# Last layer unit of a hyperbolic transformer block: earlier unread matmuls, dot products between the steps of two norm chains, another place for four squares, and new job tables

## What was changed

Four things.

1. The unread matmuls ahead of the last unit's transposes are 40, not 24, and begin when the factor `a` of the first addition is ready, not when the four centred rows are.
2. Two norm chains of the last unit (`u2_norm`, `end_norm`) are written out, with dot products between their first steps: three in the first, two in the second. ScalarE squares the four rows of `u2` before it copies the first transposes.
3. The squares of the first norm write to four rows of `mods` that nothing reads any more, so ScalarE no longer waits for the store of `u2`.
4. The job tables and the set of jobs in spare banks (`IN_SPARE`) are new throughout: the same jobs in a partly different order.

```diff
-BUSY_BEFORE_Y, BUSY_BEFORE_U2T, BUSY_BEFORE_ADA = 10, 24, 40
+BUSY_BEFORE_Y, BUSY_BEFORE_U2T, BUSY_BEFORE_ADA = 10, 40, 40
 PE_AT = {
-    HEAD: "ada.0 ada.1 ada.2 ada.3 uT.0 za.0 zv.0 zb.0 uT.1 foldT.0 ada.4 foldT.1 za.1 foldT.2 foldT.3 zv.1"
-        " zb.1 foldF.0 uT.2 ada.5 za.2 zv.2 zb.2 uT.3 foldP.0",
-    1: "foldF.1", 4: "| za.3", 6: "zv.3", 8: "zb.3 |", 10: "|", 12: "|", 14: "| |", 17: "|", 18: "|",
+    HEAD: "ada.0 ada.1 ada.2 ada.3 uT.0 za.0 zv.0 zb.0 uT.1 foldT.0 ada.4 ada.5 za.1 zv.1 zb.1 uT.2 foldT.1"
+        " foldT.2 za.2 foldT.3 zv.2 foldF.0 zb.2 uT.3",
+    1: "foldP.0", 2: "foldF.1", 5: "za.3 zv.3", 7: "zb.3", 9: "| |", 10: "|", 12: "|", 14: "| |", 17: "| |",
...
@@ ScalarE, last_unit
-                    act.wait_ge(stored, 16 * n)
                     for t in range(UT):
                         drained(act, "y", 2 * n + t)
                         square(y_sb[:, t], gz[:, t], s1[:, t:t + 1])
                         act.wait_ge(gy_ready, 2 * n + t + 1)
-                        square(x1[:, t], u2[:, t], s2[:, t:t + 1]).then_inc(ysq_ready, 1)
+                        square(x1[:, t], mods[:, 0, G1 + t], s2[:, t:t + 1]).then_inc(ysq_ready, 1)
...
                     u2_square(0)
                     u2_square(1)
-                    copy(tTs[n][:, 0:2].rearrange("p t k m -> p (t k m)"), "u2T", 2 * n)
                     u2_square(2)
                     u2_square(3)
+                    copy(tTs[n][:, 0:2].rearrange("p t k m -> p (t k m)"), "u2T", 2 * n)
@@ TensorE
                     if n == 2 * LU:
-                        pe.wait_ge(centred_ready, UT * (n // 2 + 1))
+                        pe.wait_ge(a_ready, 2 * LU + 1)
                         keep_busy(bank, BUSY_BEFORE_U2T)
@@ VectorE, last_unit
+                def clip_beside(r, n2, t, first, second, third):
+                    step(ts(n2, n2, EPS2, ALU.max), first)
+                    step(ts(r.bitcast(I32), n2.bitcast(I32), -0.5, ALU.mult, float(0x5F1FFFF9), ALU.add), second)
+                    step(tt(t, r, r, ALU.mult), third)
+                    link(stt(t, t, -RSQRT[1], n2, ALU.mult, ALU.mult))
...
                 u2_dot(0)
                 bank, freed = full(dve, "u2T", 2 * n + 1)
                 dve.tensor_copy(tTs[n][:, 2:4].rearrange("p t k m -> p (t k m)"), bank).then_inc(freed, 1)
-                u2_dot(1)
-                u2_dot(2)
-                u2_dot(3, dots_ready)
-                token_step(work, "u2_norm", n)
+                dve.wait_ge(u2sq_ready, UT * (n + 1))
+                clip_beside(r2, usq2, clip2_t, lambda: u2_dot(1), lambda: u2_dot(2), lambda: u2_dot(3, dots_ready))
+                link(ts(r2, r2, A, ALU.mult, 1.0, ALU.min))
...
-                for t in range(UT):
+                def z_dot(t, done=None):
                     dve.wait_ge(gy_ready, 2 * n + UT + t + 1)
-                    dot(gz[:, t], x1[:, t], s3[:, t:t + 1], dots_ready if t == UT - 1 else None)
-                token_step(work, "end_norm", n)
+                    dot(gz[:, t], x1[:, t], s3[:, t:t + 1], done)
+                z_dot(0)
+                z_dot(1)
+                dve.wait_ge(ysq_ready, UT * (2 * n + 2))
+                clip_beside(rs12, s12, ts12, lambda: z_dot(2), lambda: z_dot(3, dots_ready), None)
+                mark(ts(r_, r_, A, ALU.mult, 1.0, ALU.min))
```

More of the change, by code:

```diff
@@ L148 @@
 ACT_AT = {
-    HEAD: "ada.0 ada.1 u_first.0 uT.0 u_rest.0 split.0 uT.1 foldT.0 foldT.1 foldT.2 foldT.3 ada.2 ada.3 split.1"
[4 rows of a table removed]
+    HEAD: "ada.0 ada.1 u_first.0 uT.0 u_rest.0 split.0 uT.1 ada.2 ada.3 ada.4 ada.5 foldT.0 split.1 uT.2"
[4 rows of a table added]
     255: "end_tanh.2 last_unit.3",
@@ L171 @@
 SP_ORDER = (
-    "qT.0 qT.1 kT.0 kT.1 qT.2 qT.3 kT.2 kT.3 kT.4 kT.5 qT.4 qT.5 qT.6 kT.6 kT.7 qT.7 qT.8 qT.9 kT.8 kT.9"
-    " kT.10 kT.11 qT.10 qT.11 kT.12 kT.13 qT.12 qT.13 kT.14 kT.15 qT.14 qT.15 end_tanh.0 end_tanh.1"
+    "qT.0 kT.0 kT.1 qT.1 qT.2 qT.3 kT.2 kT.3 qT.4 qT.5 kT.4 kT.5 kT.6 kT.7 qT.6 qT.7 qT.8 kT.8 kT.9 qT.9"
+    " kT.10 kT.11 qT.10 qT.11 kT.12 qT.12 qT.13 kT.13 kT.14 kT.15 qT.14 qT.15 end_tanh.0 end_tanh.1"
     " end_tanh.2 last_unit.3")
@@ L227 @@
 IN_SPARE = frozenset(words(
-    "ada.0 ada.1 ada.2 ada.4 ada.5 ffF.0 ffF.2 ffF.5 ffG.4 foldF.0 foldF.1 foldT.1 foldT.3 u2T.2 u2T.3"
-    " u2T.7 uT.1 uT.2 uT.5 uT.6 y.2 y.4 y.7 y.8 za.2 za.3 za.4 za.5 za.6 za.7 zb.0 zb.4 zb.6 zv.1"))
+    "ada.0 ada.1 ada.2 ada.3 ffF.0 ffF.2 ffG.4 foldB.0 foldF.1 foldT.0 foldT.1 u2T.0 u2T.1 u2T.2 u2T.3"
+    " uT.0 uT.4 uT.5 uT.6 uT.7 y.0 y.3 y.4 y.7 y.9 za.0 za.1 za.2 za.3 za.4 za.5 za.6 za.7 zb.0 zb.3 zb.6"
+    " zv.0"))
 def bank_plan():
@@ L1140, in u2_dot @@
                     dot(u2[:, t], fg_row[:, D:2 * D], d2[:, t:t + 1], done)
+                def clip_beside(r, n2, t, first, second, third):
[3 more added lines that the diff above has]
+                    link(stt(t, t, -RSQRT[1], n2, ALU.mult, ALU.mult))
+                    link(stt(r, t, RSQRT[0], r, ALU.add, ALU.mult))
+                    link(tt(t, r, r, ALU.mult))
+                    link(stt(t, t, 64 / 9, n2, ALU.mult, ALU.mult))
+                    link(stt(t, t, -10 / 3, t, ALU.add, ALU.mult))
+                    link(stt(r, t, 5.0, r, ALU.add, ALU.mult))
                 u2_dot(0)
@@ L1144, in last_unit @@
                 dve.tensor_copy(tTs[n][:, 2:4].rearrange("p t k m -> p (t k m)"), bank).then_inc(freed, 1)
-                u2_dot(1)
-                u2_dot(2)
-                u2_dot(3, dots_ready)
-                token_step(work, "u2_norm", n)
+                dve.wait_ge(u2sq_ready, UT * (n + 1))
+                clip_beside(r2, usq2, clip2_t, lambda: u2_dot(1), lambda: u2_dot(2), lambda: u2_dot(3, dots_ready))
+                link(ts(r2, r2, A, ALU.mult, 1.0, ALU.min))
+                dve.wait_ge(dots_ready, 3 * n + 2)
+                mark(tt(d2, d2, r2, ALU.mult))
+                link(tt(r22, r2, r2, ALU.mult))
+                link(ts(d2, d2, 2.0, ALU.mult, b1_n2, ALU.add))
                 for half in range(2):
@@ L1170, in last_unit @@
                     tt(gz[:, t], y_sb[:, t], mods[:, b, G2], ALU.mult).then_inc(gy_ready, 1)
-                for t in range(UT):
+                def z_dot(t, done=None):
                     dve.wait_ge(gy_ready, 2 * n + UT + t + 1)
-                    dot(gz[:, t], x1[:, t], s3[:, t:t + 1], dots_ready if t == UT - 1 else None)
-                token_step(work, "end_norm", n)
+                    dot(gz[:, t], x1[:, t], s3[:, t:t + 1], done)
[4 more added lines that the diff above has]
+                mark(ts(r_, r_, A, ALU.mult, 1.0, ALU.min))
+                link(tt(n_, s2, r_s2, ALU.mult))
+                tt(tanh_in, n_, r_, ALU.mult).then_inc(norm_ready, 1)
                 token_step(work, "end_tanh", n)
```

## The program it belongs to

```python
ada = t_emb @ w_ada + b_ada
sh_msa, sc_msa, g_msa, sh_mlp, sc_mlp, g_mlp = jnp.split(ada, 6, axis=-1)
xn = layer_norm(logmap0(x));  xm = expmap0(xn * (1 + sc_msa) + sh_msa)
q, k, v = (_to_heads(plin(xm, w, b)) for w, b in ...)       # plin: expmap0(logmap0(x) @ w + b)
attn = softmax(einsum(logmap0(q), logmap0(k)) / sqrt(16));  out_h = expmap0(attn @ logmap0(v))
attn_out = plin(_from_heads(out_h), w_o, b_o)
x = mobius_add(x, expmap0(g_msa * logmap0(attn_out)));  residual = x
xn = layer_norm(logmap0(x));  xm = expmap0(xn * (1 + sc_mlp) + sh_mlp)
ff = plin(plin(xm, w_f1, b_f1), w_f2, b_f2)
return x_in + mobius_add(residual, expmap0(g_mlp * logmap0(ff)))
# _norm(x) = sqrt(sum(x*x)).clip(1e-7);  logmap0(x) = arctanh(clip(n)) * x / n;  expmap0(v) = tanh(n) * v / n
# mobius_add needs, for each row, sum(x*x), sum(y*y), sum(x*y)
```

## Where the time went without the edit

| what | us |
|---|---|
| median of 3 runs | 402.24 |
| the profiled execution, its own time | 400.6 |
| its span | 398.8 |
| busy: TensorE, VectorE, ScalarE, GpSimd | 347.8, 310.2, 288.2, 75.6 |
| last sums of the last attention unit end | 341.2 |
| first exponential begins | 56.1 |
| granted TensorE clock, 350 to 360, 360 to 370, 370 to 380, 380 to 390 us | 0.67, 0.55, 0.97, 0.84 |
| two linked 128x4 steps of the norm chain, start to start (375.40, 375.60) | 0.20 |
| two dot products of 128x256, start to start (387.44, 387.78) | 0.34 |
| ScalarE's wait ahead of the first square of the last unit, for the store of the rows before | 9.58 |

### Its profile

How to read it: one execution, slowest core, us unless ns; L and a number is a source line. 1 busy time by engine, 2 the same in 40 slices (tenths; PEclk the granted TensorE clock), 3 DMA queues, 4 the chain that set the end, 5 groups by cost and what they waited for, 6 DMA issues and landing times.

```text
span 398.8 us, 6475 instructions
## 1 busy us (share of the span) xinstructions
PE 347.8 (87%) x2144; PEld 134.2 (34%) x2144; DVE 310.2 (78%) x1076; ACT 288.2 (72%) x408; POOL 75.6 (19%) x201
## 2 busy tenths in 40 slices
PE   8999999989989999999989989999998989632750
PEld 5356665113222342234412211441411262211540
DVE  4879979964878878998897839677848867779796
ACT  1252348999997969979899999979999949141231
POOL 2032202221010002323215040233131242200000
PEclk9999999999999999999999999999999999965985
DMA  8940550550060520400007100000100000000001
GB/s 282 366 158 7 98 107 2 107 105 2 0 107 1 101 8 2 87 19 2 0 2 99 61 2 1 2 2 0 54 1 2 0 1 2 39 14 2 0 0 53
DMA packets 37779, 18.91 MB, mean 47 GB/s; under 512 B 34545, under 2 KB 34801, under 8 KB 37490
## 3 DMA queue, kind: packets, MB, share of 16 engines
q1 hardware_dynamic: 36592, 16.78, 17.9%
q10 hardware_dynamic: 1154, 1.72, 1.4%
HBM read 8.01 MB, written 2.10 MB: 25 GB/s over the span
## 4 chain that ended last, share of the span: by engine, by line
PE 43%; DVE 23%; ACT 22%; issue 9%; POOL 1%; DVEq 0%; POOLq 0%; ACTq 0%
ACT probs L709 15%; PE acc_ps L899 8%; PE acc_ps L772 8%; PE sc_ps L772 7%; ACT w_sb L709 6%; PE sc_ps L883 6%; DVE small L1449 3%; PE sc_ps L804 3%; DVE small L1441 3%; DVE proj L1449 2%; PE sc_ps L795 2%; PE sc_ps L827 2%; PE sc_ps L787 2%; DVE qT L1449 2%; PE sc_ps L800 2%
## 5 line engine op out<-in xcount | busy, mean ns | idle before, releaser
L709 ACT ACTIVATE probs<-sc_ps 128x1024 f32<-128x1024 f32 x192 | 183.6, 1045 | 12.0 <-PE sc_ps L883 11.2
L899 PE MATMUL acc_ps<-probs,v 128*17 128x512 f32 x768 | 98.2, 597 | 0.6 <-ACT probs L709 0.2
L883 PE MATMUL sc_ps<-qT,kT 64*128 64x512 f16 x512 | 84.7, 383 | 12.9 <-ACT probs L709 8.0
L709 ACT ACTIVATE w_sb<-sc_ps 128x1024 f32<-128x1024 f32 x64 | 63.6, 1048 | 12.2 <-PE sc_ps L883 11.9
L883 PEld LDWEIGHTS sc_ps<-qT,kT 64*128 64x128 f16 x512 | 20.0, 93 | 122.3 <-ACT probs L709 74.1
L1441 POOL TENSOR_TENSOR small<-small 128x4 f32<-128x4 f32 (+2 forms) x113 | 45.5, 412 | 58.8 <-DVE small L1441 33.1
L1445 POOL TENSOR_SCALAR small<-small 128x4 f32<-128x4 f32 (+3 forms) x40 | 10.9, 272 | 157.7 <-DVE small L943 69.5
L899 PE MATMUL acc_ps<-w_sb,v 128*17 128x512 f32 x256 | 33.6, 597 | 0.5 <-ACT w_sb L709 0.5
L1449 DVE SCALAR_TENSOR_TENSOR small<-small 128x4 f32<-128x4 f32 (+3 forms) x156 | 29.7, 194 | 4.9
L899 PEld LDWEIGHTS acc_ps<-probs,v 128*17 128x17 f32 x768 | 15.0, 95 | 36.7 <-issue 28.9
L772 PE MATMUL acc_ps<-wqkv_sb,proj 128*128 128x512 f32 (+1 forms) x64 | 24.9, 524 | 1.2 <-ACT proj L651 0.8
(11 more groups left out here) (165 smaller groups left out, 496.7 us busy)
## 6 DMA issues: line engine op xcount, KB each, us to landing
qT<-in_w_ada SPq DMA_DIRECT2D x3, 512.0 KB, 8.5
out_x<-lay SPq DMA_DIRECT2D x3, 512.0 KB, 2.6
attn<-in_w_f SPq DMA_DIRECT2D x1, 1024.0 KB, 15.1
w_sb<-in_w_f SPq DMA_DIRECT2D x1, 1024.0 KB, 17.9
x_sb<-in_x SPq DMA_DIRECT2D x2, 512.0 KB, 19.6
wqkv_sb<-in_w_qkv SPq DMA_DIRECT2D x1, 768.0 KB, 13.3
x_sb<-in_x SPq DMA_DIRECT2D x2, 256.0 KB, 4.7
x_sb<-in_x ACTq DMA_DIRECT2D x2, 256.0 KB, 4.8
```

The lines of the kernel that those rows point to most:

```text
L709: act.activation(probs_at[kt % RING][:, 2 * (n % 2):2 * (n % 2) + 2], sc_ps[:, SLOT[n]], ACT.Exp, scale=1.0 / math.sqrt(HD)).then_inc(prob ...
L883: mm = pe.matmul(sc_ps[:, SLOT[n], j], kT[rows, b, 2 * hg + n % 2, P * kt:P * (kt + 1)], qT[rows, b, 2 * hg + n % 2, QW * qh:QW * (qh + 1) ...
L899: mm = pe.matmul(acc_ps[32 * j:32 * j + HD + 1, g % 2], v1[:, TB * b + kt, HG * hg + j], probs_at[n % RING][:, j], start=(kt == 0), stop=( ...
```

## Forecast, written ahead of the run

Behind 341 us only the last layer unit runs, and VectorE's chain sets the end. Transposes 1.8 us plus dot products 0.7 us give 2.5 us off the tail, with 0 for attention: 399.7 us, range 397.4 to 402.3.

## Measured

New time over old: 0.9854, so faster.

The changed kernel takes 396.40 us (median of 4 runs, 395.86 to 396.44); the kernel before, in the runs beside it, 402.22 us (400.38 to 403.71). The ratio is 0.9854, 95% interval 0.9813 to 0.9896. A second set of runs on one chip gave 396.14 us against 400.81 us, ratio 0.9885 (0.9865 to 0.9906), so 4.7 us is the better figure for the gain; the kernel before is the one whose runs wander. The two profiled executions also differ by 4.7 us: 400.6 us (span 398.8) and 395.86 us (span 394.1).

The account below looks back on a forecast made before the run.

Parts of the forecast that it names:

- the transposes: Last unit's tail: unread matmuls end before the rows are ready, so VectorE's copy of the transposes starts about 1.8 us earlier.
- five dot products between chain steps: Last unit's norm chains: dot products placed beside chain steps save 0.14 us each, 0.7 us in all.
- The freed square wait gives nothing: Last unit's first norm: no gain, since the last squares wait for VectorE's fourth row, not for the store.
- 0 for the tables: Attention stage: the new job tables' reordering counts 0, uncertain by 1.5 us either way, as TensorE's work is the same.
- the 1.9 us that I thought possible: Start of attention: the first exponential can start some 1.9 us earlier without the fold ahead of it; counted as 0.
- The strongest way to the other side: Clock falls in the 2 us gap, folded products at half speed lose 2 us; attention bubbles 2 us: 404 us; slower: 0.13.

Follow-up runs that it names:

- the repeat: The changed kernel run once more, unaltered, against a fresh set of runs of the kernel before: 396.14 us against 400.81 us, ratio 0.9885.

## Looking back

### Why the prediction was right about the transposes and wrong about the output stage

I forecast 399.7 us, within 397.4 to 402.3. It became 396.4. The direction was right, and the gain was twice as large as forecast: 4.7 us in the profiles, and in the steadier of two comparisons, against 2.5.

**The main cause.** Two changes make up 3.6 of the 4.7 us. (1) 24 unread matmuls kept TensorE busy when the rows to be transposed were ready. Started at the first sum, 40 of them end before those rows; with this alone put back the kernel took 398.28 us instead of 396.1 to 396.4, and VectorE's idle time ahead of its copy of the transposes was 2.16 us instead of 0.47. (2) In the output stage two waits ran side by side, one in VectorE's line (the third output product waited for the second's PSUM bank, the buffer that both write) and one in ScalarE's (the squares waited for a store). The change took away both, and the stretch from the last attention sums to the first norm chain fell from 12.5 to 10.6 us. With the store's wait alone put back it was 12.0 us and the kernel took 397.61 us against 396.14 us in the same set. With nothing but the banks of the third and fourth product exchanged in the old kernel it was 12.0 us too, and the kernel took 400.94 us against 401.01 us. With the old tables and banks under the changed code it took 397.59 us. The rest is 0.6 us from dot products between chain steps and some 0.6 us by which attention happened to begin earlier in this pair of profiles, less 0.2 us for one new wait behind the transposes.

**Right: the transposes.** I had 1.8 us from VectorE's wait for them. Putting the old unread matmuls back lengthened the stretch around the transposes by 1.7 us (7.95 against 6.26). This is the mechanism as forecast, and no luck.

**Right in kind, a little high: five dot products between chain steps, 0.7 us.** They brought 0.4 us in the first chain and 0.2 in the second. Three dot products and two, at the 0.14 us each that I had read, make 0.42 and 0.28.

**Wrong: "The freed square wait gives nothing".** This step failed, together with the next. I had read that the last squares wait for VectorE's fourth row and not for the store. That is what the old trace shows: ScalarE began its squares late but had caught up when the fourth row came. But the change moves the fourth row too. Once VectorE has its last dot product out 1.8 us earlier (by the new banks and the high clock), ScalarE, with eight squares of 0.40 us behind a store that frees them 2.2 us after the first row is there (347.63, 349.81), is the one to be waited for: VectorE idled 1.32 us for it both with the bank order alone and with the store's wait put back into the changed kernel. ScalarE's 0.29 us of idle time ahead of the last squares was all the slack that it had behind the store, and the change needed 1.8. I took the wait as free because something else ended last in the old trace. With the store's wait put back alone, the changed kernel lost 1.5 us.

**Wrong: 0 for the tables.** For the order of attention 0 was near enough: from the first exponential to the last sums it is 285.0 us with the new tables and 285.1 with the old, and the first exponential began only 0.2 us earlier in the mean of five profiles against three, not the 1.9 us that I thought possible. What I passed over is that the same block of the diff has the set of spare banks, with `y.9` in it where `y.8` was: the last unit's third and fourth output products change places. VectorE's two waits for those products, 0.89 and 0.82 us, stood in the profile, and a look at which bank each product takes would have shown that the third need not wait any longer. I had also written that VectorE is busy 28 us between 340 and 370 us; the trace gives 25.1 us, and these waits lie in the rest. The missing term was 1.9 us between the two profiles, 1.4 us of it whatever the clock did: by an estimate from the run with old tables, products at the high clock would have given the old kernel 12.0 us instead of 12.5. Exchanging the banks alone shortened the stretch by 0.5 us and left the kernel's time where it was.

**The strongest way to the other side.** I named a fall of the clock in the 2 us behind the unread matmuls. It does happen, and costs little. In the profiled execution of the changed kernel the first folded product's matmuls of 256 columns took 1.22 us for the first two, in the repeat 0.70 us. VectorE waited 0.25 us for the product in the first and not at all in the second, because the norm chain runs beside it. With the old tables under the changed code the clock had fallen already at the second group of transposes, and VectorE waited 0.5 us longer for them. The later folded product is not waited for in either.

**The other 1.1 us.** The first comparison says 5.8 us, the second 4.7, both well over the 2.5 of the forecast. The changed kernel gave 396.40 and 396.14 us; the kernel before gave 402.2 us in 4 runs, then 401.0 in 26 and 400.8 in 7, ranging from 399.6 to 404.5. The kernels that wander have the 24 unread matmuls on the path: they took 6.85, 8.21, 6.77 and 6.79 us in four profiles, depending on when the clock rose. The ones with the 40 early matmuls, which end before anybody needs TensorE, stayed in much narrower bounds: 395.6 to 396.5 us for the changed kernel in 8 runs, 397.5 to 398.0 with the store's wait in 4 (with the tables of before, and so products that may meet either clock, 396.3 to 399.7). That this is why is argued from those rows; no run isolates it, and 8 and 4 runs are few beside the 37 of the kernel before, of which 8 took over 402 us.

### What to carry to other kernels

A wait that ends nothing in the old trace may end something in the new one: for each stage list the chain of every engine with its earliest possible end. A gain in the longest chain counts only down to the second-longest. Two waits of like length side by side are worth little singly (here at most 0.5 us of 1.9 for the banks) and the whole together, so test them together before dropping either. When a diff has tables of hundreds of entries, as here, where their order did next to nothing, search first for those that touch the stretch that nothing overlaps, the last stage above all, and look there for which buffer each job takes. Unread matmuls that are to keep TensorE's clock up belong where they end before the data come. What runs past the data is on the path (here 1.7 us of 6.8), and it moves with the clock. Whether they pay at all is open: no run leaves them out.

### What the runs showed of the hardware that I had not expected

TensorE's clock is not a function of the program. Two profiled executions of the changed kernel, the first and its repeat, differ behind the same transposes:

```profile
368.75 0.63 PE L780 MATMUL sc_ps<-identf,lay 128*128 128x128 f32 x4 [0.23 <-DVE lay L1471]
...
369.69 1.22 PE L933 MATMUL sc_ps<-fg,v 128*128 128x256 f32 x2 [0.31 <-ACT v L652]
```

```profile
368.75 0.63 PE L780 MATMUL sc_ps<-identf,lay 128*128 128x128 f32 x4 [0.23 <-DVE lay L1471]
...
369.69 0.70 PE L933 MATMUL sc_ps<-fg,v 128*128 128x256 f32 x2 [0.31 <-ACT v L652]
```

The granted clock from 369 to 374 us is 0.66 in the first and 1.00 in the repeat. Between kernels it is the same. Behind the same products and the same 2.88 us of idle time, four float32 matmuls of 256 columns took 1.95 us in the kernel before and 1.13 us with the changed code and the old tables (granted clock 0.76 and 0.87 of full over the same 5 us), and 24 matmuls of 512 columns behind 14 to 16 us of idle time took from 6.77 to 8.21 us. The two levels are 1.2 and 2.4 GHz, as the granted clock of 0.50 and 1.00 shows.

The Trainium skill says in "TensorE: Matmul & The Clock Gate", section "What's actually happening", that the unit which watches TensorE's activity runs freely, so that the same kernel warms up at another point from run to run. The traces agree: the 24 matmuls spread by 1.4 us over four kernels, and the one kernel's two executions differ as shown. A kernel with such a stretch on its path needs more than a handful of runs. Four put the kernel before at 402.2 us, 26 at 401.0.
